# Layer 0's down weights resident on the chip, expert loads during attention, 13 result tiles, and all scatters ahead of the adds

## The diff under test

- The down weights of all 32 experts have a place on the chip (`wd`), and four loads of eight experts each bring them in; a block picks its expert's part by a register.
- Experts 8 to 22 are loaded by one DMA after the shared expert of layer 0 is done, and experts 23 to 31 one by one at blocks 8 to 16.
- There are 13 result tiles in place of 7. One add is issued at the last scatter of the last pass, and all others follow it.
- The numbers of passes are read once for two blocks.
- The tiles lie at other addresses, and layer 1's dense weights are loaded together at block 128, after PE's gate and up product of that block, in place of blocks 40 to 46.

The core of the diff, with the addresses cut short; the host lays `wdn0` out as 88 x 32 x 512 for it:

```diff
-WD_RING, YB_RING = 3, 7
+YB_RING = 13
...
-W_EARLY = 8
-W_CHUNKS = ((0, W_EARLY),) + tuple((low, low + 4) for low in range(W_EARLY, E0, 4))
+W_EARLY, W_BESIDE = 8, 23
+W_CHUNKS = (0, W_EARLY), (W_EARLY, W_BESIDE), (W_BESIDE, 27), (27, E0)
+D_CHUNKS = (0, 8), (8, 16), (16, 24), (24, E0)
+D_CHUNK_AT = {2: 2, 8: 3}
+LATE_EXPERT_AT = 8
...
-FIRST_BYTES = 55296
-SHARED1_AT = 40
+DENSE_BYTES, EXPERTS1_BYTES, STEP_BYTES = W_EARLY * EXPERT_BYTES, 38912, 12288
+LATE_EXPERTS = E0 - W_BESIDE
+DENSE1_AT = W_EARLY * T // P
...
-CAREFUL = 32
-EARLY_ADDS, ADD_EVERY = 5, 3
+CAREFUL, TOGETHER = 32, 2
+EARLY_ADDS, ADD_EVERY = 1, 16
...
-        ACC_AT = BASE
-        TOK_AT = ACC_AT + 16384
-        W_AT = TOK_AT + NT * ROW * 4 + 16384
-        LATE_AT = W_AT + FIRST_BYTES
+        TOK_AT = BASE
+        XN_AT = TOK_AT + NT * ROW * 4
+        ACC_AT = XN_AT + 16384
+        SUMS_AT = ACC_AT + 16384
+        W_AT = SUMS_AT + 33024
+        LATE_AT = W_AT + DENSE_BYTES + EXPERTS1_BYTES
+        FIN_AT = LATE_AT + STEP_BYTES
         RING_AT = W_AT + E0 * EXPERT_BYTES
-        SUMS_AT = RING_AT + 16192
-        BUF_AT = SUMS_AT + 33024
+        BUF_AT = RING_AT + 16192
...
@@ -451,18 +461,16 @@
                 e = W_CHUNKS[c][0] + i
                 sp.dma_start(wgu[:, e], wgu0[:, e]).then_inc(w_in[c], 16)
 
-            def down_weights(g):
-                e = sp.value_load(table[0:1, g:g + 1], min_val=0, max_val=E0 - 1)
-                if g >= WD_RING:
-                    sp.wait_ge(d_mm, g - WD_RING + 1)
-                sp.dma_start(wd[:, g % WD_RING].rearrange("p a n -> p (a n)"),
-                             wdn0[bass.ds(e, 1), :, :].rearrange("a p n -> p (a n)"))\
-                    .then_inc(wd_in[g % WD_RING], 16)
+            def down_weights_in(c):
+                low, high = D_CHUNKS[c]
+                sp.dma_start(wd[:, low:high].rearrange("p e a n -> p (e a n)"),
+                             wdn0[:, low:high].rearrange("p e n -> p (e n)")).then_inc(wd_in[c], 16)
 
             def block_rows(g):
                 n, b = layer(g)
-                if g < CAREFUL:
-                    counts = [sp.value_load(need[0:1, n_, g:g + 1], min_val=PASS, max_val=PASS * TOPK0 // 2)
+                if g < CAREFUL and g % TOGETHER == 0:
+                    last = g + TOGETHER - 1
+                    counts = [sp.value_load(need[0:1, n_, last:last + 1], min_val=PASS, max_val=PASS * TOPK0 // 2)
                               for n_ in range(2)]
                     for n_ in range(2):
                         sp.wait_ge(passes[n_], counts[n_])
...
             sp.wait_ge(filled, 16 * FILLED)
             sp.wait_ge(xg_blank[1], 16 * BLANK_STORES[1])
-            sp.wait_ge(table_done, 1)
-            for g in range(WD_RING):
-                down_weights(g)
+            sp.wait_ge(needs_known, 1)
+            sp.wait_ge(w_done, 2)
+            sp.wait_ge(placed, 1)
+            sp.wait_ge(sh_dn_mm, NT)
+            experts_in(1)
+            sp.wait_ge(kv_mm, NT)
+            down_weights_in(0)
             for b in range(BATCH):
                 sp.wait_ge(attn_added, 4 * b + 4)
                 sp.dma_start(accs[0][blk(b), :].rearrange("(p j) d -> p j d", j=4), acc[:, 4 * b:4 * b + 4, :])\
                     .then_inc(acc_st, 16)
-            sp.wait_ge(needs_known, 1)
             for g in range(AHEAD):
                 block_rows(g)
-            experts_in(1)
+            sp.wait_ge(acc_st, 16 * BATCH)
+            down_weights_in(1)
 
             for g in range(NB0):
-                if g + WD_RING < NB0:
-                    down_weights(g + WD_RING)
                 if g + AHEAD < NB0:
                     block_rows(g + AHEAD)
-                if 2 + g // 4 < len(W_CHUNKS):
-                    expert_in(2 + g // 4, g % 4)
-                if g == SHARED1_AT:
+                if g in D_CHUNK_AT:
+                    down_weights_in(D_CHUNK_AT[g])
+                if 0 <= g - LATE_EXPERT_AT < LATE_EXPERTS:
+                    e = W_BESIDE + g - LATE_EXPERT_AT
+                    c = 2 if e < W_CHUNKS[2][1] else 3
+                    expert_in(c, e - W_CHUNKS[c][0])
+                if g == DENSE1_AT:
+                    sp.wait_ge(gu_mm, W_EARLY * T // P)
                     sp.dma_start(shw1[:], sh_gu1).then_inc(shared_in[1], 16)
                     sp.dma_start(shd1[:], sh_dn1).then_inc(shared_in[1], 16)
-                if g == SHARED1_AT + 3:
                     sp.dma_start(og[:], w_og).then_inc(og_in, 16)
-                if g == SHARED1_AT + 6:
                     sp.dma_start(kq[:], w_kq).then_inc(kq_in, 16)
                 if 0 <= g - CLOSED_AT < 2 * NBLK and (g - CLOSED_AT) % 2 == 0:
                     q = (g - CLOSED_AT) // 2
                     if q == 0:
                         sp.wait_ge(added_to[0], 16 * adds_to(0))
+                        sp.wait_ge(d_mm, NB0 - E0 // 2)
                     rows_by_chunk(acc, accs[0], slice(4 * q, 4 * q + 4), sums_early[q])
 
+            sp.wait_ge(d_mm, NB0)
             sp.wait_ge(added_to[1], 16 * adds_to(1))
             for q in range(NBLK):
                 rows_by_chunk(sum_a, accs[1], slice(4 * q, 4 * q + 4), sums_a[q])
...
@@ -916,14 +931,12 @@
             def block_down(g, c):
                 if c == 0:
                     pe.wait_ge(ht_done, g + 1)
-                    if g < NB0:
-                        pe.wait_ge(wd_in[g % WD_RING], 16 * (g // WD_RING + 1))
+                    for n, (low, _) in enumerate(D_CHUNKS):
+                        if g == low:
+                            pe.wait_ge(wd_in[n], 16)
                     if g >= 1:
                         pe.wait_ge(y_done, g)
-                if g < NB0:
-                    w = wd[:, g % WD_RING, c, :]
-                else:
-                    w = dn1[:, bass.ds(expert[g], 1), c, :].rearrange("p a n -> p (a n)")
+                w = (dn1 if g >= NB0 else wd)[:, bass.ds(expert[g], 1), c, :].rearrange("p a n -> p (a n)")
                 mm = pe.matmul(bank[7][:, 0:D], ht[:, g % 2, c, :], w, start=c == 0, stop=c == 1,
                                skip_group_check=True)
...
             def block_result(g):
                 act.wait_ge(d_mm, g + 1)
+                if g == 0:
+                    act.wait_ge(filled, 16 * FILLED)
                 if g >= YB_RING:
                     act.wait_ge(added_to[ACC_OF[g - YB_RING]], 16 * (adds_before(g - YB_RING) + 1))
                 v.copy(yb[:, g % YB_RING, :], bank[7][:, 0:D]).then_inc(y_done, 1)
```

More of the change, by code:

```diff
@@ L151, in build @@
         BASE, END = 4224, 229368 // 32 * 32
-        ACC_AT = BASE
-        TOK_AT = ACC_AT + 16384
-        W_AT = TOK_AT + NT * ROW * 4 + 16384
-        LATE_AT = W_AT + FIRST_BYTES
+        TOK_AT = BASE
[5 more added lines that the diff above has]
+        FIN_AT = LATE_AT + STEP_BYTES
         RING_AT = W_AT + E0 * EXPERT_BYTES
-        SUMS_AT = RING_AT + 16192
-        BUF_AT = SUMS_AT + 33024
+        BUF_AT = RING_AT + 16192
         BESIDE_AT = BUF_AT + 6144
         SMALL_AT = BESIDE_AT + 14080
-        main = region(ACC_AT, RING_AT)
-        acc = main("acc", [P, NT, D])
+        main = region(TOK_AT, SUMS_AT)
         tokw = main("tok", [P, NT, ROW])
         xn = main("xn", [P, KD, T])
-        wgu = main("wgu", [P, E0, KD, 2 * F0])
+        acc = main("acc", [P, NT, D])
+        wgu = region(W_AT, RING_AT)("wgu", [P, E0, KD, 2 * F0])
         tok = tokw[:, :, 0:D]
         tok_id = tokw[:, :, ROW_ID].bitcast(U32)
-        xb = region(RING_AT, SUMS_AT)("xb", [P, RING, ROW])
-        wd = region(BUF_AT, BESIDE_AT)("wd", [FH, WD_RING, 2, D])
-        buf = region(BESIDE_AT, SMALL_AT)
+        xb = region(RING_AT, BUF_AT)("xb", [P, RING, ROW])
+        wd = region(XN_AT, W_AT)("wd", [FH, E0, 2, D])
+        buf = region(BUF_AT, SMALL_AT)
+        yb = buf("yb", [P, YB_RING, D])
         xt = buf("xt", [P, 2, KD, P])
@@ L176, in build @@
         ht = buf("ht", [FH, 2, 2, P])
-        yb = buf("yb", [P, YB_RING, D])
         small = region(SMALL_AT, END)
@@ L194, in build @@
         reset = small("reset", [P, E0, NT])
+        tot1 = small("tot1", [P, NT, 1])
         beside = region(BESIDE_AT, SMALL_AT)
@@ L202, in build @@
         zeros = blank("zeros", [P, FILL // FILLS])
-        EARLY_AT = W_AT + W_EARLY * EXPERT_BYTES
-        early = region(EARLY_AT, RING_AT)
+        EARLY_AT, BESIDE_W_AT = W_AT + W_EARLY * EXPERT_BYTES, W_AT + W_BESIDE * EXPERT_BYTES
+        early = region(EARLY_AT, BESIDE_W_AT)
         blank_rows = early("blank_rows", [P, CHUNK, ROW])
@@ L209, in build @@
         end_sum = early("end_sum", [P, ENDS])
-        w0 = early("w0", [P, KD, 4 * D])
         shw0 = early("shw0", [P, KD, 2 * SHARED])
         shd0 = early("shd0", [P, SC, D])
[L213 to L216, removed]
         score = early("score", [P, NT, E0])
@@ L235, in build @@
         passes_ = early("passes_", [1, 2, CAREFUL])
-        a_nat = early("a_nat", [P, 4, D])
-        at_ = early("a_turned", [P, KD, BLK])
```

(46 more changed lines are left out.)

## The program it belongs to

```python
xn = layernorm(x)                                   # 2048 x 256
combine = route(xn)                                 # 2048 x 32, 8 entries a token are not zero
for wg, wu, wd, cw in experts:                      # 32 of them
    h = silu(xn @ wg.T) * (xn @ wu.T)               # 2048 x 176
    acc = acc + cw[:, None] * (h @ wd.T)
x = x + linear_attention(xn) + acc + shared_expert(xn)
# layer 1: layernorm, gated linear attention, 8 experts with 2 a token, a shared expert
```

## Baseline

| | before |
|---|---|
| time, median of 3 runs | 968.18 us (960.6 to 969.08) |
| time of the profiled execution (its span) | 962.0 us |
| PE busy | 831.6 us (86%) |
| GpSimd busy | 489.9 us (51%) |
| VectorE busy | 357.7 us (37%) |
| ScalarE busy | 315.1 us (33%) |
| adds of results, GpSimd | 198, 1558 ns each, 5.2 us to landing |
| loads of rows, SyncE | 198, 144.5 KB each, 3.5 us to landing |
| loads of down weights of layer 0, SyncE | 159, 176.0 KB each |
| DMA queue of SyncE and ScalarE | 113.92 MB, 36.8% of 16 engines' span |
| DMA queue of GpSimd | 54.39 MB, 30.7% of 16 engines' span |
| matmul with gate and up weights (L901) | 636 in layer 0, 467 ns each |
| matmul with down weights (L927) | 636 in layer 0, 381 ns each |

### Profiler output for the unedited kernel

How to read it: one execution, slowest core, us unless ns; L and a number is a source line. 1 busy time by engine, 2 the same in 40 slices (tenths; PEclk the granted TensorE clock), 3 DMA queues, 4 the chain that set the end, 5 groups by cost and what they waited for, 6 DMA issues and landing times.

```text
span 962.0 us, 15528 instructions
## 1 busy us (share of the span) xinstructions
PE 831.6 (86%) x3722; PEld 577.0 (60%) x3722; DVE 357.7 (37%) x1065; ACT 315.1 (33%) x846; POOL 489.9 (51%) x383
## 2 busy tenths in 40 slices
PE   2969997868787998999999999991598989999993
PEld 2637764655454665666666666660355766777772
DVE  4642236742122232323233332332525723334445
ACT  4322221113232332333333333330631123444441
POOL 4016777776754564665656666543203715533330
PEclk9889998998899999999999999996699999999997
DMA  9449973358998899998888998897501345533335
GB/s 365 171 178 364 386 243 118 130 186 257 268 243 203 171 207 236 185 185 184 180 185 186 185 185 186 182 236 199 200 1 50 111 124 93 99 61 53 45 99 186
DMA packets 93844, 171.40 MB, mean 178 GB/s; under 512 B 12256, under 2 KB 63072, under 8 KB 91272
## 3 DMA queue, kind: packets, MB, share of 16 engines
q1 hardware_dynamic: 56416, 113.92, 36.8%
q0 software_dynamic: 36768, 54.39, 30.7%
q10 hardware_dynamic: 576, 2.10, 0.6%
HBM read 92.40 MB, written 77.96 MB: 177 GB/s over the span
## 4 chain that ended last, share of the span: by engine, by line
PE 71%; DMA 8%; DVE 8%; SPq 5%; issue 4%; ACT 3%; POOL 2%; ACTq 0%; DVEq 0%; POOLq 0%
PE banks L901 20%; PE banks L927 14%; PE banks L743 4%; PE banks L886 4%; PE banks L723 4%; PE banks L912 4%; DMA xb<-xg 3%; DMA accs<-yb,xb 3%; PE banks L793 3%; PE banks L675 2%; SPq L465 2%; PE banks L712 2%; PE banks L768 2%; PE banks L1039 1%; PE banks L971 1%
## 5 line engine op out<-in xcount | busy, mean ns | idle before, releaser
L598 POOL DMA_INDIRECT accs<-yb,xb x198 | 308.5, 1558 | 278.4 <-ACT yb L1184 225.6
L901 PE MATMUL banks<-wgu,xt 128*128 x636 | 237.2, 467 | 0.3 <-ACT xt L1172 0.3
L1594 DVE SCALAR_TENSOR_TENSOR hid<-sg,xb,banks 128x176 f32<-128x176 f32 x198 | 78.7, 397 | 379.1 <-ACT sg L1178 379.1
L590 POOL DMA_INDIRECT xg<-tok,slot_int x160 | 157.9, 987 | 102.6 <-issue 50.4
L927 PE MATMUL banks<-wd,ht 88*128 88x256 f32 x636 | 182.8, 381 | 1.0 <-DVE ht L1587 1.0
L1172 ACT COPY xt<-banks 128x256 f32<-128x256 f32 x198 | 73.7, 372 | 266.5 <-PE banks L886 266.5
L886 PE MATMUL banks<-cst,xb 128*128 128x128 f32 x396 | 109.9, 279 | 32.1 <-DMA xb<-xg 31.1
L927 PEld LDWEIGHTS banks<-wd,ht 88*128 88x128 f32 x636 | 96.9, 192 | 41.4 <-issue 24.5
L901 PEld LDWEIGHTS banks<-wgu,xt 128*128 128x128 f32 x636 | 97.9, 194 | 36.8 <-issue 21.8
L912 PE MATMUL banks<-cst,hid 128*88 128x128 f32 x396 | 108.3, 274 | 0.0
L886 PEld LDWEIGHTS banks<-cst,xb 128*128 128x128 f32 x396 | 56.2, 143 | 86.5 <-DMA xb<-xg 47.0
(11 more groups left out here) (216 smaller groups left out, 870.8 us busy)
## 6 DMA issues: line engine op xcount, KB each, us to landing
xb<-xg SPq DMA_DIRECT2D x198, 144.5 KB, 3.5
wd<-in_wdn SPq DMA_DIRECT2D x159, 176.0 KB
accs<-zeros SPq DMA_DIRECT2D x16, 544.0 KB, 10.8
xg<-blank_rows SPq DMA_DIRECT2D x7, 1156.0 KB, 18.7
wgu<-in_wgu SPq DMA_DIRECT2D x20, 352.0 KB, 5.2
accs<-yb,xb POOLq DMA_INDIRECT x198, 5.2
wgu<-in_wgu SPq DMA_DIRECT2D x1, 2816.0 KB, 26.6
gu<-in_wgu SPq DMA_DIRECT2D x1, 2816.0 KB
```

What stands on the lines that cost most here:

```text
L590: pool.indirect_dma_start(xg[n], bass.IndirectOffsetOnAxis(ap=(slot_int1 if n else slot_int)[:, t, k:k + 1], axis=0), tokw[:, t, :], None) ...
L598: pool.indirect_dma_start(accs[a], bass.IndirectOffsetOnAxis(ap=xb[:, g % RING, ROW_ID:ROW].bitcast(U32), axis=0), yb[:, g % YB_RING, :], ...
L901: mm = pe.matmul(bank[2 + g % 2][:, 0:2 * F0], xt[:, g % 2, k, :], w[:, bass.ds(expert[g], 1), k, :].rearrange("p a n -> p (a n)"), start= ...
L1594: v.scalar_tensor_tensor(out=hb_[:, g % 2, :], in0=sg[:, g % 2, :], scalar=weight, in1=bank[2 + g % 2][:, F0:2 * F0], op0=ALU.mult, op1=AL ...
```

## Expected

Layer 0's expert blocks were taken as bound by TensorE, with SyncE's instruction stream losing about 40 us near the start. 40 us recovered less 11 of new costs made 29 us faster: 939 us, range 927 to 955.

## Timing with the edit

Run time went down by 3.0%.

The changed kernel takes 937.6 us (median of 4 runs, 933.85 to 941.0) against 968.07 us (960.6 to 969.08) for the kernel before: a ratio of 0.970, 95% interval 0.966 to 0.975. The profiled executions have spans of 939.0 and 962.0 us, a difference of 23 us, so the two traces show about three quarters of the 30 us between the medians.

A forecast was written before the change was run, and what follows sets the result against it.

The forecast's parts named there:

- SyncE's instructions are the cause of the loss at the start: Layer 0's first expert blocks: SyncE's reads, wait and issues put 3.4 us between row loads; about 40 us lost, mostly there.
- a wait for PE there: Between row loads of neighbouring layer 0 blocks: SyncE waits for PE to free one of three down tiles; no separate size.
- PE then sets the pace, 393 us for 159 blocks: Layer 0's expert blocks: SyncE needs under 2 us a block, PE 2.47 us, 393 us for 159.
- 40 us recovered less 11 of new costs: Layer 0's expert blocks: 40 us lost time recovered, less 11 us of stalls and other costs, so 29 us faster.
- the 7 us for a slow clock, late loads and the four loads at block 128: Layer 0's blocks: slow clock at their start, some late loads and four layer 1 loads cost perhaps 7 us more.
- The postponed adds cost 2 to 4 us: Block 14's rows need block 0's slot; adds start near 240 us, rows come about 250 us: 2 to 4 us stall.
- some late loads: Layer 0's blocks: loads arriving late, one of three costs put together at perhaps 7 us.
- Strongest other way: the postponed adds stay behind, 992 us: Layer 0's adds pass at 2.9 us, tying PE; blocks end near 675 us, total 992; slower by over 1%: 0.04.
- 8.8 us for each add: Layer 0's adds: each lands 8.8 us after issue, so with three accumulators in turn they pass at 2.9 us.

## Review

### Why the prediction was right, and where its sum was off

**The main cause.** The changed kernel takes 937.6 us against 968.07 because SyncE no longer loads down weights for each block. The kernel before loaded them anew for each of the 159 blocks of layer 0, with a read of a table, a wait for PE, an issue of a DMA and 176 KB in the same in-order instruction stream and queue that bring the rows. Taking these loads out of the old kernel, with nothing else changed, gave 932.5 us against 967.8, at least as much as the whole change (937.6). Putting back reads and waits alone gave 939.5, a small DMA of 16 KB with them 950.6, and the full 176 KB is the old kernel with 967.9. So in this order of putting them back, and by the medians, about half of the 35 us is work of SyncE's instruction stream (7 + 11) and half is traffic (17); by the profiled executions the traffic is only a third (10 of 31 us). In another order the pieces could come out otherwise, as they don't add up independently.

**"SyncE's instructions are the cause of the loss at the start": right for the start, but not all that the loads cost.** In the trace before, 3.38 us lie between two row loads near 270 us, made of issues and reads only, against 2.47 us that a block takes PE. The prediction also named a wait for PE there; from 216 to 330 us it came to 6.6 us in six waits, so it mattered little. Blocks 16 to 28 took 3.34 us each, and take 2.49 after the change. Whether the loads of down weights beside them are of 16 or 176 KB, ten row loads go out from 264 to 300 us, where PE could take 14.6 blocks. Over blocks 0 to 40 the old kernel took 101.4 us without the down loads, 108.9 with their reads and waits, 120.9 with loads of 16 KB and 126.4 with those of 176 KB: 19.5 us for the instructions and 5.5 for the bytes. The table's read alone, replaced by a constant while all loads stayed, was worth 14 us (953.5). But the sum had no term for the bytes. They made a row load land in 3.8 us in place of 2.6 in the opening. Beside the loads of layer 1's dense weights, at blocks 40 to 50, the kernel with 176 KB took 5 us longer than that with 16 KB, and before the last add 3 us; of the 5 us a part has another cause, as the kernel with reads and waits alone lost 2.6 us there too. The Trainium skill says in DMA: Bandwidth & Descriptors, Issuing engines are not separate DMA queues, that the sequencer's time to initiate a DMA is usually small relative to the DMA itself. The trace agrees for a single one: issuing a row load took 0.33 us and its landing 3.5 us. But in SyncE's timeline the issues follow one another while earlier loads are still landing, and issuing a load of 16 KB a block cost about 11 us over the kernel, against 17 us for the other 160 KB.

**"PE then sets the pace, 393 us for 159 blocks": right.** From block 28 to block 144 the changed kernel needs 289.6 us, 2.50 us a block (397 us for 159, slightly more than the 393 that were worked out from counted matmuls). The settled pace was the same before and after, with a DMA share of 0.68 in place of 0.90.

**"40 us recovered less 11 of new costs": the terms were mis-sized.** From the first turn of rows to the copy of the last block's result the profiled executions took 434.6 us before and 417.5 after, 41.6 and 24.5 over 393 (4 us of each are the settled pace itself, 397). So 17 us were recovered in the blocks, not 29. What stayed is not made of the costs that were forecast. Against the 7 us for a slow clock, late loads and the four loads at block 128 stand waits for rows of 10.35 us at blocks 6, 9 and 15, each at the first rows that were issued behind one of the new loads of down weights, which bring eight experts in 1.4 MB. The four loads at block 128 cost nothing that shows: blocks 128 to 144 took 39.9 us, the settled pace. The slow clock isn't a new cost: from 216 to 264 us the granted clock was 0.87 and 0.86 before and 0.83 and 0.88 after, which by an estimate from these shares is 6.5 and 7 us lost, so it belonged to the 40 us and wasn't recovered. Pace, waits and clock together make about 21 of the 24.5 us. Two smaller gains, 3.6 us at the last adds and 2.5 us after them, had not been counted. They make 23 us in the profiled pair, and the medians are 30 apart because of which executions were profiled. The changed kernel's took 940.8 us, with a span of 939.0, 3 us above its median; the old kernel's, with a span of 962.0, comes by the same difference to about 964 us, 4 below its median. The predicted 939 us met 937.6 with the right mechanism but with luck in the sum: 12 us too many were forecast for the blocks, 6 came from gains that weren't counted, and the rest lies in the spread of the executions.

**"The postponed adds cost 2 to 4 us": the wrong culprit.** The opening did cost more than forecast: the changed kernel is 10 us behind the old one at block 6, and PE waits 15.4 us for rows. This isn't due to the adds: two of the three waits behind the first one, 4.40 and 4.55 us, are at blocks 6 and 9, whose rows need no add, and only the 1.40 us at block 15 lie behind one. With 7 result tiles and the adds woven in as before, the time is the same (938.0 us) and a row load took 22.13 us to land behind two loads of 1.4 MB. With the adds left late but the large loads of down weights cut into loads of one expert, blocks 0 to 12 ran at the settled pace (29.9 us against 44.2) and only the wait for the very first rows was left. The forecast had them at most among "some late loads", one of three things put at 7 us together. The Trainium skill, in DMA: Bandwidth & Descriptors, Queues, rings and completion order, says that each DMA engine takes the descriptors of one issuing engine's ring in order; the 22.13 us agree with it, as the row load was issued behind two loads of together 2.8 MB on the same engine, 5.7 and 0.5 us after them. The total time of that last kernel, 935.6 us (ratio 0.959 to 0.971), doesn't stand apart from the change's (0.966 to 0.975), since its PE then waited 4.3 us for weights at block 16. How much of the opening could be had in full stays open.

**"Strongest other way: the postponed adds stay behind, 992 us": didn't happen.** Its premise, 8.8 us for each add, was exceeded for a short time: the first add took 11.27 us and that of block 3 about 14.9. With the 1.4 MB loads cut into small ones the first add landed in 3.8 us. After the opening the adds were fast enough to catch up. Adds landed in 3.8 us in the median over the kernel, less than before (5.2), PE ran at its settled pace from block 16 on, and by block 32 the adds were issued within 1 us of their results.

**What the parts are worth.** Down weights kept on the chip: the whole gain. 13 tiles with postponed adds: nothing that can be measured. The early expert loads weren't tried alone, but the old kernel without per-block down loads reached 932.5 us with its expert loads where they were.

### What to carry to other kernels

An engine that only issues DMAs has a pace of its own, here 3.38 us a block against PE's 2.47. Add up its issues and register reads for one step and compare the sum with the step's time on the busiest engine; where it is longer, take a read, a wait or a load out of the stream before anything is rearranged. Loads of 1.4 MB in front of row loads in the same queue made one of these land after 22.13 us instead of a median of 2.7 in that kernel; cut into loads of one expert each, PE no longer waited for rows after the first. So look for large loads in front of small urgent ones, cut and spread them, and let each consumer wait only for its own piece, or it stalls, as PE did here for 4.3 us at block 16, where one wait covered eight loads.

### What the runs showed of the hardware

- A read of one word to a register on SyncE took 472 ns in the median, 260 to 812 ns, over 62 reads. The Trainium skill gives a floor of about 600 ns for it (DMA: Bandwidth & Descriptors, Latency and other measured facts); here the instruction alone is often shorter. With the 0.15 us of register work behind each read the median comes to 0.62 us, near the page's figure, but the shortest, 0.41 us, still lies below it, and the measurement decides. Reads of the counts in the kernel before (ns minimum/median/maximum, first and last start):

```profile
L465 SPq TENSOR_LOAD <-need x62: 260/472/812, 214.0 to 316.3; - x62
```

- What a read costs the kernel depends on what else is in the stream: one read a block was worth 14 us with the loads in place, and about 7 us, together with its wait, without them.
- With 0.90 or 0.68 of the DMA engines' time taken, PE ran at the same 232 to 233 matmuls in 48 us. Where the traffic did cost time, PE was waiting for rows: in the opening (blocks 0 to 40, 126.4 us with down loads of 176 KB against 120.9 with 16 KB) and beside the loads of layer 1's dense weights.
- TensorE's granted clock fell to 0.50 (1.2 GHz) right behind idle times of 4.40 and 4.55 us. In the kernel with small down loads, which had neither, it was 1.00 from 240 to 264 us.
